# First attention of a two-layer transformer kernel: softmax per group of four units in whole operations, one break for the low exponentials, value projections and heads at other steps

## The chip, the cores and the metric

The kernel runs on eight cores of one Trainium2 chip. Each core has one batch row of 256 tokens with 128 channels and shares nothing with the others. The metric is device time in microseconds of the slowest core.

## The reference

Two layers, each `x + ga * attention(norm(x))`, then `x + gb * experts(norm(x))`, all float32. The change touches the first attention (16 heads of 64):

```python
scores = jnp.einsum('bhid,bhjd->bhij', q, k) * scale
kerple = -p * jnp.log1p(a * dist[None])
combined = jnp.concatenate([attn_t, kerple_t], axis=-1)
hdn = jax.nn.gelu(jnp.dot(combined, w1) + b1, approximate=False)
refined = jnp.dot(hdn, w2) + b2
scores = scores + kerple[None] + refined
scores = jnp.where(causal[None, None], scores, -jnp.inf)
weights = jax.nn.softmax(scores, axis=-1)
out = jnp.einsum('bhij,bhjd->bhid', weights, v)
```

So each query and key pair passes 32 numbers (16 scores, 16 distance terms) through a small two-layer net, over heads; its 16 results are added to the scores before the softmax.

## The kernel before, in words

Every engine has a program written out by hand (`block.sync`, `block.gpsimd`, `block.scalar`, `block.vector`, `block.tensor`), with semaphores between them; what stands earlier in an engine's program runs earlier, and a wait holds all behind it. There is no scheduler.

The attention goes through these stages. Norm and modulation: `Setup.load` fetches three parts of `wmod`, `Setup.pe` turns them into columns by matmuls of one column. Projections: `pe_project` for two halves of 128 tokens and four quads of heads, `dve_rope` and `pool_rope` behind each. Scores: `pe_score(h, g)`, copied out with the scale by `act_scores` and `dve_scores`.

Then the small net and the softmax. A **unit** is eight queries with all 16 heads on the 128 partitions and its keys along the free side; there are 32 units (`UNITS`), 16 in the low half of the queries and 16 in the high half, and four make a **group** (`UPG`, eight groups, with 32, 64, ... 256 keys by group). `STEPS` lists 22 steps: 0 to 5 take the low units four or two at a time, 6 to 21 one high unit each ("high step 0" to 15, `at` in the code). A step is `pe_transpose` into PSUM, copies by `act_ta` (ScalarE) and `dve_tb` (VectorE), `pe_hidden`, `act_gelu`, `pe_logits`, and `dve_logits`, which adds the table of distance and mask, writes the logits to `logits_probs` and keeps the row's maximum. TensorE transposes step n + 1 before it does the logits of step n - 1.

The softmax of a group: `dve_negate` turns the maxima round, `act_exps` runs an Exp for each unit with the maximum as bias and the row sum as by-product, `dve_weights` inverts the sums and multiplies one part of the units, `pool_weights` (GpSimd) the other. `pe_turn` transposes the weights of a group, `act_turned` or `dve_turned` copies them out by head, `pe_heads` multiplies with the values, `pe_out` projects. The values come from `pe_values`, in steps 2 to 5, copied by ScalarE (`act_values`). ScalarE needs its Exp table for the exps and its Gelu table for the steps. The exps of groups 0 to 3 run between step 5 and step 6, those of groups 4 and 5 behind step 14 (`EARLY`, `EARLY_AT`), those of 6 and 7 in the tail, among the units of the first expert layer (`TAIL_EXPS`, `TAIL_WEIGHTS`, `TAIL_TURNS`), where VectorE also does that layer's gates (`dve_gate`).

`keep_warm` is a matmul of a spare tile whose result nobody reads.

## Time and profile before

| | us |
|---|---|
| median of 3 runs (251.41 to 252.56) | 251.96 |
| the profiled execution, its own time | 253.1 |
| its span on the slowest core | 250.4 |
| TensorE busy in the span | 232.1 (93%) |
| VectorE busy | 143.6 (57%) |
| ScalarE busy | 127.8 (51%) |
| GpSimd busy | 77.5 (31%) |

The profile's chain of waits lies to 74% on TensorE, 8% on ScalarE, 7% on VectorE, 3% on a transfer. A busy share is an average over stages with different limits, so a stage is read by itself: the table of stretches gives each engine's busy time and TensorE's granted clock between two marks, 1.00 being 2.4 GHz and 0.50 1.2 GHz. The marks used are the first projection (12.63), the first hidden matmul of step 0 (27.49), the first scores of the high half (46.17), hidden of step 6 (57.22), of step 16 (82.22), of step 21 (92.64), and the heads of the high half (106.50). In the profile's rows PE is TensorE, PEld its weight load, DVE VectorE, ACT ScalarE, POOL GpSimd, SP SyncE.

### The profile page before, as it was taken

The numbers are of one execution on the slowest core, as the hardware profiler recorded it, in microseconds if no ns is written. First come the engines' busy times: TensorE is split into PE (matmuls) and PEld (weight loads), VectorE is DVE, ScalarE is ACT, GpSimd is POOL, SyncE is SP. The second block draws the span as 40 slices with busy tenths as digits, with TensorE's granted clock in tenths as the row PEclk, the third lists the DMA queues.
The fourth block names the chain that finished last, engine by engine and source line by source line (L and its number), as shares of the span: only waits on it lengthen the run. The fifth ranks groups of instructions, "written<-read, shape, count | busy, mean of one in ns | idle before, by whom it ended". The sixth has DMA issues, their size and how long they took to land.

```text
span 250.4 us, 5584 instructions; the slowest of 8 cores (247.3 to 250.4 us)
## 1 busy us (share of the span) xinstructions
PE 232.1 (93%) x1946; PEld 202.4 (81%) x1946; DVE 143.6 (57%) x606; ACT 127.8 (51%) x383; POOL 77.5 (31%) x139
## 2 busy tenths in 40 slices
PE   8598999867999999999999999999899999999995
PEld 7597865555778657999989978878798999999994
DVE  2268155471655687936797776785455444544432
ACT  6043125693349649501214663687436565565573
POOL 5449040062000120200310240145046475356431
PEclk9999679996899999999999999999999999999999
DMA  6449996392000006999400000000000000000000
GB/s 146 153 128 238 200 209 245 123 358 105 3 0 0 4 0 217 288 311 340 192 3 0 3 0 1 3 0 1 3 1 3 0 3 0 0 4 4 0 12 10
DMA packets 8219, 20.73 MB, mean 83 GB/s; under 512 B 1696, under 2 KB 6048, under 8 KB 7552
## 3 DMA queue, kind: packets, MB, share of 16 engines
q1 hardware_dynamic: 7328, 19.27, 26.3%
q10 hardware_dynamic: 864, 1.12, 1.5%
q8 instruction: 15, 0.25, 0.4%
q14 instruction: 12, 0.10, 0.1%
HBM read 17.37 MB, written 0.13 MB: 70 GB/s over the span
## 4 chain that ended last, share of the span: by engine, by line
PE 74%; ACT 8%; DVE 7%; issue 5%; DMA 3%; POOL 1%; POOLq 0%; ACTq 0%; DVEq 0%
PE bank L1188 11%; PE bank L1214 10%; PE bank L589 8%; PE bank L806 8%; PE bank L605 4%; DMA e_w<-in_wmod 3%; PE bank L451 3%; PE bank L838 3%; PE bank L126 3%; ACT logits_probs L635 3%; PE bank L561 3%; PE bank L712 2%; PE bank L133 2%; PE bank L1084 2%; PE bank L157 2%
## 5 line engine op out<-in xcount | busy, mean ns | idle before, releaser
L1198 ACT ACTIVATE scores<-bank,pars 128x128 f32<-128x128 f32 x128 | 36.5, 370 | 21.8 <-PE bank L1188 21.7
L1188 PE MATMUL bank<-scores,e_w 128*128 128x128 f32 x256 | 34.6, 278 | 0.0
L1214 PE MATMUL bank<-scores,e_w 128*128 128x128 f32 x256 | 33.9, 276 | 0.0
L181 POOL TENSOR_TENSOR rstd<-var_plus_eps,neg_half 128x1 f32<-128x1 f32 x16 | 8.9, 553 | 75.5 <-DVE var_plus_eps L176 75.5
L1188 PEld LDWEIGHTS bank<-scores,e_w 128*128 128x128 f32 x256 | 31.1, 192 | 0.5 <-POOL scores L1168 0.2
L1214 PEld LDWEIGHTS bank<-scores,e_w 128*128 128x128 f32 x256 | 31.0, 192 | 0.0
L589 PE MATMUL bank<-e_w,mlp_w 128*128 128x256 f32 (+4 forms) x88 | 23.4, 394 | 4.2 <-ACT e_w L571 3.0
L806 PE MATMUL bank<-qk,e_w 128*128 128x128 f32 (+1 forms) x192 | 26.0, 278 | 0.0
L1237 DVE SCALAR_TENSOR_TENSOR scores<-bank,pars,scores 128x128 f32<-128x128 f32 x32 | 11.2, 351 | 21.4 <-PE bank L1214 17.5
L806 PEld LDWEIGHTS bank<-qk,e_w 128*128 128x128 f32 (+1 forms) x192 | 22.9, 182 | 0.7 <-issue 0.3
L589 PEld LDWEIGHTS bank<-e_w,mlp_w 128*128 128x128 f32 x88 | 16.0, 215 | 8.7 <-issue 4.8
L571 ACT ACTIVATE e_w<-bank 64x256 f32<-64x256 f32 (+4 forms) x22 | 7.4, 337 | 29.3 <-PE bank L561 29.3
L815 ACT ACTIVATE rope_parts<-bank 128x256 f32<-128x256 f32 (+1 forms) x24 | 9.1, 379 | 25.3 <-PE bank L806 20.5
L576 DVE COPY e_w<-bank 64x256 f32<-64x256 f32 (+4 forms) x22 | 8.3, 379 | 15.8 <-PE bank L561 15.5
L647 POOL TENSOR_SCALAR logits_probs<-logits_probs,inv_row_sum 128x32 f32<-128x32 f32 (+5 forms) x14 | 7.9, 579 | 30.1 <-DVE inv_row_sum L656 30.1
L133 PE MATMUL bank<-spare 128*128 128x128 f32 x86 | 15.7, 322 | 1.0 <-DVE spare L1544 1.0
L1010 ACT ACTIVATE logits_probs<-logits_probs 128x128 f32<-128x128 f32 (+1 forms) x32 | 14.2, 444 | 3.7 <-DVE logits_probs L1000 3.7
L1026 POOL TENSOR_SCALAR logits_probs<-logits_probs 128x128 f32<-128x128 f32 (+1 forms) x9 | 7.1, 797 | 27.4 <-DVE logits_probs L1034 27.4
L133 PEld LDWEIGHTS bank<-spare 128*128 128x128 f32 x86 | 13.4, 229 | 1.7 <-DVE spare L1544 1.0
L597 ACT ACTIVATE hidden<-bank,cols 128x512 f32<-128x512 f32 (+4 forms) x22 | 13.1, 595 | 1.9 <-PE bank L589 1.9
L605 PE MATMUL bank<-hidden,mlp_w 128*64 128x256 f32 (+4 forms) x88 | 13.0, 374 | 0.5 <-ACT hidden L597 0.5
L464 DVE TENSOR_TENSOR e_w<-bank,rope 128x1024 f32<-128x1024 f32 x8 | 9.8, 1225 | 5.3 <-PE bank L451 4.9
(167 smaller groups left out, 476.7 us busy)
## 6 DMA issues: line engine op xcount, KB each, us to landing
e_w<-in_e_w SPq DMA_DIRECT2D x4, 2048.0 KB, 20.7
e_w<-in_e_w SPq DMA_DIRECT2D x4, 960.0 KB, 10.5
e_w<-kerple_shifted SPq DMA_DIRECT2D x2, 1024.0 KB, 12.7
a_w<-in_a_w SPq DMA_DIRECT2D x1, 1041.0 KB, 12.2
e_w<-in_w_qk SPq DMA_DIRECT2D x4, 256.0 KB, 8.5
e_w<-kerple_shifted SPq DMA_DIRECT2D x2, 256.0 KB, 3.9
w_v_o<-in_w_v SPq DMA_DIRECT2D x1, 512.0 KB, 6.4
w_v_o<-in_w_o SPq DMA_DIRECT2D x1, 512.0 KB, 5.0
```

What stands on the lines that cost most here:

```text
L133: pe.matmul((k.spare_ps if bank is None else bank)[:, 0:P], k.spare, k.spare, start=True, stop=True)
L464: dve.tensor_tensor(self.parts[:, g % 2], places, tables, ALU.mult).then_inc(self.rope_parts, 1)
L589: mm = pe.matmul(side_by_side(self.hid_ps[n % 2][:, a * w:a * w + w], STEPS[n]), weights, step_columns(values, STEPS[n]), start=True, stop ...
L597: act.activation(self.hid[:, n % 2, 0:2 * w], self.hid_ps[n % 2][:, 0:2 * w], ACT.Gelu, bias=self.cols[:, 3:4])\
L605: mm = pe.matmul(self.step_ps(n)[64 * half:64 * half + 64, 0:w], self.w2, self.hid[:, n % 2, half * w:half * w + w], start=False, stop=Tru ...
L806: mm = pe.matmul(self.up_place(h, u)[:, j, a, :], self.w[:, e, c0:c0 + n], self.xe[:, e, :], start=True, stop=True)
L815: act.activation(self.tanh[0:self.rows(u), at % 2], self.up_place(h, u)[:, :, 0, :], ACT.Tanh, scale=0.5)\
L1010: op = act.activation(self.probs[:, at % self.SLOTS, cols], self.masked[:, at % self.MASKED, cols], ACT.Exp, scale=-1.0, bias=self.low[:, ...
L1188: mm = pe.matmul(self.h_ps[g % self.UPS][:, P * fc:P * fc + P], self.w[:, i // HALVES, e, P * fc:P * fc + P], self.xe[:, g % self.XS, :], ...
L1198: op = act.activation(self.hid[:, g % self.HS, fc, :], self.h_ps[g % self.UPS][:, P * fc:P * fc + P], ACT.Gelu, bias=self.par(i // HALVES, ...
L1214: mm = pe.matmul(self.y_ps[g % 2][:, 0:P], self.w[:, i // HALVES, e, F1 + P * fc:F1 + P * fc + P], self.hid[:, g % self.HS, fc, :], start= ...
L1237: dve.scalar_tensor_tensor(self.tw[:, e, :], self.y_ps[g % 2][:, 0:P], self.par(i // HALVES, 2 * E1 + e), self.comb[:, i % HALVES, e, :], ...
```

## The change

**Softmax.** The maxima are kept in the order in which a group's units lie in memory (`spot`). A group's maximum is subtracted from its logits by one whole operation with two inputs, on GpSimd or, for groups 4 and 7, on VectorE (`group_shift`). `act_exps` is then one Exp for the whole group, without bias and sums. `dve_weights` sums the four rows in one `tensor_reduce`, inverts, and for groups 5 to 7 multiplies 2, 3 and 3 units in one operation; GpSimd multiplies all of groups 0 to 4 and the rest.

**The break.** The exps of groups 0 to 4 run in one break, behind the gelu of high step 4 (step 10); group 5's move to the tail.

**Moves.** The values: one projection after the high scores, one at high step 0, two at high step 5, copied by VectorE. Turns of the low half come in pairs at high steps 6 and 7; heads at 8, the output projection and the norm's mean at 9, what follows them one step later. The low scores each move one projection earlier, the last two modulation parts move from behind them into steps 0 and 1, and five spare matmuls take that place. VectorE and ScalarE each copy two heads of every quad of high scores. `wmod` part 0 moves from ScalarE's queue to SP's, the third windows ahead of `w_v`, `w_o` behind all the first layer's expert weights.

The diff, cut to its core:

```diff
...
-EARLY = (GROUPS // 2, GROUPS // 2 + 1)
-EARLY_AT = UPG * len(EARLY)
+BREAK = UPG
...
     def pe_values(self, pe, n):
         if n == 0:
             pe.wait_ge(self.v_loaded, 16)
-            pe.wait_ge(self.rope_parts, HALVES * QUADS)
+            pe.wait_ge(self.s_act, 2 * QUADS - 1)
+            pe.wait_ge(self.s_dve, QUADS - 1)
...
-    def act_values(self, act, n):
-        act.wait_ge(self.v_done, n + 1)
-        act.activation(self.v[:, n // 2, BANK * (n % 2):BANK * (n % 2 + 1)], self.proj_ps[n % 2], ACT.Copy)\
-           .then_inc(self.v_out, 1)
+    def dve_values(self, dve, n):
+        dve.wait_ge(self.v_done, n + 1)
+        dve.tensor_copy(self.v[:, n // 2, BANK * (n % 2):BANK * (n % 2 + 1)], self.proj_ps[n % 2]).then_inc(self.v_out, 1)
...
-    def dve_negate(self, dve, g):
-        units = slice(UPG * g, UPG * g + UPG)
-        dve.wait_ge(self.logit_out, UPG * (g + 1))
-        dve.tensor_scalar(self.neg[:, units], self.top[:, units], -1.0, None, ALU.mult).then_inc(self.neg_ready, 1)
...
+    SHIFTS_POOL, SHIFTS_DVE = (0, 1, 2, 3, 5, 6), (4, 7)
+    def group(self, g):
+        return step_columns(self.probs, range(UPG * g + UPG - 1, UPG * g - 1, -1))
+    def group_shift(self, eng, g):
+        keys = unit_keys(UPG * g)
+        eng.wait_ge(self.logit_out, UPG * (g + 1))
+        top = self.top[:, UPG * g:UPG * g + UPG].unsqueeze(2).broadcast_to([P, UPG, keys])
+        return eng.tensor_tensor(self.group(g), self.group(g), top, ALU.subtract)
...
     def act_exps(self, act, g):
-        act.wait_ge(self.neg_ready, g + 1)
-        for u in range(UPG * g, UPG * g + UPG):
-            off, _ = unit_columns(u)
-            cols = slice(off, off + unit_keys(u))
-            op = act.activation(self.probs[:, cols], self.probs[:, cols], ACT.Exp, bias=self.neg[:, u:u + 1],
-                                accum_out=self.tot[:, u:u + 1])
-        op.then_inc(self.exp_done, 1)
...
+        if g in self.SHIFTS_DVE:
+            act.wait_ge(self.shift_dve, self.SHIFTS_DVE.index(g) + 1)
+        else:
+            act.wait_ge(self.shift_pool, self.SHIFTS_POOL.index(g) + 1)
+        act.activation(self.group(g), self.group(g), ACT.Exp).then_inc(self.exp_done, 1)
...
+    BY_POOL = (4, 4, 4, 4, 4, 2, 1, 1)
+    DVE_GROUPS = (5, 6, 7)
+    def weigh(self, eng, g, first, end):
         eng.wait_ge(self.inv_ready, g + 1)
-        for u in units:
-            off, _ = unit_columns(u)
-            cols = slice(off, off + unit_keys(u))
-            op = eng.tensor_scalar(self.probs[:, cols], self.probs[:, cols], self.inv[:, u:u + 1], None, ALU.mult)
-        return op
-    def by_pool(self, g):
-        return 3 if g < GROUPS // 2 else int(g in self.POOL_GROUPS)
+        keys = unit_keys(UPG * g)
+        part = self.group(g)[:, first:end]
+        inv = self.inv[:, UPG * g + first:UPG * g + end].unsqueeze(2).broadcast_to([P, end - first, keys])
+        return eng.tensor_tensor(part, part, inv, ALU.mult)
...
         units = slice(UPG * g, UPG * g + UPG)
         dve.wait_ge(self.exp_done, g + 1)
+        dve.tensor_reduce(self.tot[:, units], self.group(g), AX.X, ALU.add).then_inc(self.summed, 1)
+        dve.wait_ge(self.summed, g + 1)
         dve.reciprocal(self.inv[:, units], self.tot[:, units]).then_inc(self.inv_ready, 1)
-        first = UPG * g + self.by_pool(g)
-        self.weigh(dve, g, range(first, UPG * g + UPG)).then_inc(self.probs_ready, 1)
+        if g in self.DVE_GROUPS:
+            self.weigh(dve, g, self.BY_POOL[g], UPG).then_inc(self.probs_ready, 1)
...
-        self.weigh(pool, g, range(UPG * g, UPG * g + self.by_pool(g))).then_inc(self.pool_ready, 1)
+        self.weigh(pool, g, 0, self.BY_POOL[g]).then_inc(self.pool_ready, 1)
...
         g, jb = self.TURNS[n]
-        pe.wait_ge(self.probs_ready, g + 1)
-        if g in self.POOL_GROUPS:
-            pe.wait_ge(self.pool_ready, self.POOL_GROUPS.index(g) + 1)
+        pe.wait_ge(self.pool_ready, g + 1)
+        if g in self.DVE_GROUPS:
+            pe.wait_ge(self.probs_ready, self.DVE_GROUPS.index(g) + 1)
+        if n < HALVES:
+            pe.wait_ge(self.v_out, HALVES + n + 1)
...
-    TAIL_EXPS, TAIL_WEIGHTS, TAIL_TURNS = (None, None, 0, 1), (None, None, 1, 2), (0, 1, 2, 3)
+    TAIL_EXPS, TAIL_WEIGHTS, TAIL_TURNS = (None, 0, 0, 1), (None, 0, 1, 2), (0, 1, 2, 3)
...
         sp.dma_start(k.x, d["x"]).then_inc(k.x_loaded, 16)
+        setup.load(sp, 0)
         for g in range(QUADS):
...
         a0.sp_windows(sp, 1)
+        a0.sp_windows(sp, 2)
         sp.dma_start(a0.w_v, d["w_v"]).then_inc(a0.v_loaded, 16)
-        a0.sp_windows(sp, 2)
...
-            if i == 1:
-                sp.wait_ge(a0.v_done, 2 * HALVES)
-                sp.dma_start(a0.w_o, d["w_o0"]).then_inc(a0.o_loaded, 16)
+        sp.wait_ge(a0.v_done, 2 * HALVES)
+        sp.dma_start(a0.w_o, d["w_o0"]).then_inc(a0.o_loaded, 16)
         sp.dma_start(a1.flat, d["a1_w"]).then_inc(a1.w_loaded, 16)
...
+        for g in range(GROUPS // 2):
+            a0.pool_shift(pool, g)
+        for g in range(GROUPS // 2 + 1):
+            a0.pool_weights(pool, g)
+        a0.pool_shift(pool, GROUPS // 2 + 1)
+        norms[0].pool_root(pool, AT_E0)
+        e0.r.exp(pool, 0)
+        a0.pool_shift(pool, GROUPS // 2 + 2)
+        for g in range(GROUPS // 2 + 1, GROUPS):
+            a0.pool_weights(pool, g)
+        norms[1].pool_root(pool, AT_E0)
+        e0.r.exp(pool, 1)
...
-        setup.load(act, 0)
...
-            if n >= 2:
-                a0.act_values(act, n - 2)
-        a0.act_scores(act, 1, 0)
-        a0.act_exps(act, 0)
-        a0.act_scores(act, 1, 1)
-        for g in range(1, GROUPS // 2):
-            a0.act_exps(act, g)
-        setup.act_table(act, ACT.Gelu)
...
+        for g in range(QUADS):
+            a0.act_scores(act, 1, g)
...
+            if at == BREAK + 1:
+                setup.act_table(act, ACT.Gelu)
             a0.act_gelu(act, n)
-            if n == STEPS_LOW + EARLY_AT:
-                for g in EARLY:
+            if at == BREAK:
+                for g in range(GROUPS // 2 + 1):
                     a0.act_exps(act, g)
+            if at in (BREAK + 2, BREAK + 3):
+                a0.act_turned(act, 2 * (at - BREAK - 2))
...
-        for g in range(GROUPS // 2 - 1):
-            a0.dve_negate(dve, g)
-        a0.dve_scores(dve, 0, 1)
+        a0.dve_scores(dve, 0)
         a0.dve_logits(dve, STEPS_LOW - 1)
-        a0.dve_negate(dve, GROUPS // 2 - 1)
-        a0.dve_scores(dve, 1, 1)
-        a0.dve_weights(dve, 0)
-        for g in range(2, QUADS):
-            a0.dve_scores(dve, g, 0)
-            a0.dve_scores(dve, g, 1)
-            a0.dve_weights(dve, g - 1)
+        for g in range(1, QUADS):
+            a0.dve_scores(dve, g)
...
-            if at == 0:
-                a0.dve_weights(dve, GROUPS // 2 - 1)
-            if 1 <= at <= GROUPS // 2:
-                a0.dve_turned(dve, at - 1)
-            if at == EARLY_AT:
-                for g in EARLY:
-                    a0.dve_negate(dve, g)
+            if at < HALVES:
+                a0.dve_values(dve, at)
+            if at == BREAK:
+                a0.dve_shift(dve, GROUPS // 2)
+            if at == BREAK + 1:
+                a0.dve_weights(dve, 0)
+                a0.dve_values(dve, 2)
+                a0.dve_weights(dve, 1)
+                a0.dve_weights(dve, 2)
+                a0.dve_values(dve, 3)
+                a0.dve_weights(dve, 3)
+                a0.dve_weights(dve, 4)
...
-        for g in range(EARLY[-1] + 1, GROUPS - 1):
-            a0.dve_negate(dve, g)
         a0.dve_logits(dve, len(STEPS) - 1)
-        a0.dve_negate(dve, GROUPS - 1)
-        e0.dve_xe(dve, 0, 1)
+        a0.dve_shift(dve, GROUPS - 1)
         for u in range(NU):
             for g in range(GROUPS // 2):
                 if TAIL_WEIGHTS[g] == u:
...
                 a0.dve_turned(dve, GROUPS // 2 + 5)
             e0.dve_gate(dve, 0, u)
+            if u == 0:
+                e0.dve_xe(dve, 0, 1)
             if u == NU - 2:
                 e0.dve_xe(dve, 1, 0)
             for g in (0, 1, 3):
...
                 pe.wait_ge(norms[1].normed, 1)
                 pe.wait_ge(setup.copied, 1)
-            if g >= 3:
-                a0.pe_score(pe, 0, g - 3)
+            if g >= 2:
+                a0.pe_score(pe, 0, g - 2)
         for g in range(2):
             a0.pe_project(pe, 1, g)
-            a0.pe_score(pe, 0, QUADS - 3 + g)
-        a0.pe_score(pe, 0, QUADS - 1)
-        setup.pe(pe, 1)
-        setup.pe(pe, 2)
+            a0.pe_score(pe, 0, QUADS - 2 + g)
+        keep_warm(pe, k, 5, b[3])
         a0.pe_transpose(pe, 0)
         for n in range(STEPS_LOW):
             a0.pe_hidden(pe, n)
...
                 a0.pe_transpose(pe, n + 1)
             if n < 2:
                 a0.pe_project(pe, 1, n + 2)
-            else:
-                a0.pe_values(pe, n - 2)
+                setup.pe(pe, n + 1)
             if n >= 1:
                 a0.pe_logits(pe, n - 1)
         a0.pe_score(pe, 1, 0)
...
         for g in range(1, QUADS):
             a0.pe_score(pe, 1, g)
-        pe.wait_ge(a0.s_dve, 4)
-        keep_warm(pe, k, 6, b[0])
+        a0.pe_values(pe, 0)
         a0.pe_transpose(pe, STEPS_LOW)
         for n in range(STEPS_LOW, len(STEPS)):
             at = n - STEPS_LOW
             a0.pe_hidden(pe, n)
             if n + 1 < len(STEPS):
                 a0.pe_transpose(pe, n + 1)
-            if at == 1:
-                a0.pe_turn(pe, 0)
+            if at == 0:
+                a0.pe_values(pe, 1)
+            if at == 9:
+                a0.pe_out(pe, 0)
             if at >= 1:
                 a0.pe_logits(pe, n - 1)
-            if 2 <= at <= GROUPS // 2:
-                a0.pe_turn(pe, at - 1)
-            if at == EARLY_AT:
+            if at == BREAK + 1:
+                a0.pe_values(pe, 2)
+                a0.pe_values(pe, 3)
+            if at in (BREAK + 2, BREAK + 3):
+                a0.pe_turn(pe, 2 * (at - BREAK - 2))
+                a0.pe_turn(pe, 2 * (at - BREAK - 2) + 1)
+            if at == 8:
                 a0.pe_heads(pe, 0, 0)
                 a0.pe_heads(pe, 0, 1)
-                a0.pe_out(pe, 0)
+            if at == 9:
                 pe.wait_ge(a0.x_done, 1)
                 norms[0].pe_mean(pe, AT_E0, x(0))
-            if at == 9:
+            if at == 10:
                 norms[0].pe_var(pe, AT_E0)
-            if at == 10:
+            if at == 11:
                 norms[0].pe_wide(pe, AT_E0)
-            if at == 11:
+            if at == 12:
                 e0.pe_logits(pe, 0)
             if at == 15:
                 e0.pe_wide(pe, 0, 0)
```

Three places show how the rows move. First SP, its first transfers. Before:

```order
L1392 DMA x<-in_x 128x256
L1394 DMA e_w<-in_w_qk 128x512 x4
L1395 DMA mlp_w<-in_mlp_w 128x320
L427 DMA e_w<-kerple_shifted 64x8x64 x2
L427 DMA e_w<-kerple_shifted 64x8x128 x2
L1398 DMA w_v_o<-in_w_v 128x1024
```

and in the changed kernel:

```order
L1410 DMA x<-in_x 128x256
L1328 DMA e_w<-in_wmod 128x384
L1413 DMA e_w<-in_w_qk 128x512 x4
L1414 DMA mlp_w<-in_mlp_w 128x320
L433 DMA e_w<-kerple_shifted 64x8x64 x2
L433 DMA e_w<-kerple_shifted 64x8x128 x2
```

`in_wmod` is new here; it stood second on ScalarE's queue. Second, ScalarE at the break of the changed kernel (ACTIVATE to `e_w` is a step's copy, to `hidden` its gelu, to `logits_probs` an Exp, to `scores` a turned copy):

```order
L577 ACTIVATE e_w<-bank 64x192
L603 ACTIVATE hidden<-bank,cols 128x384
L654 ACT_TABLE_LOAD
L654 ACTIVATE logits_probs<-logits_probs 128x4x32
L654 ACTIVATE logits_probs<-logits_probs 128x4x64
L654 ACTIVATE logits_probs<-logits_probs 128x4x96
L654 ACTIVATE logits_probs<-logits_probs 128x512
L654 ACTIVATE logits_probs<-logits_probs 128x4x160
L577 ACTIVATE e_w<-bank 64x192
L1316 ACT_TABLE_LOAD
L1316 ACTIVATE first_call<-first_call 128x1
L603 ACTIVATE hidden<-bank,cols 128x384
```

The copy of the step after next stands behind the five exps, and the next gelu behind the second table load; before, 16 exps of single units stood between steps 5 and 6. Third, VectorE in the tail, from the last logits on. Before:

```order
L619 ISA logits_probs,row_max<-bank,kerple_bias_mask 128x256
L619 ISA row_max 128x1
L626 TENSOR_SCALAR neg_row_max<-row_max 128x4
L786 TENSOR_TENSOR qk<-h,bank 128x512
L823 SCALAR_TENSOR_TENSOR rope_parts<-rope_parts,bank 128x256
L827 SCALAR_TENSOR_TENSOR qk<-rope_parts,bank 128x256
L702 COPY scores<-bank 128x16x32
L656 RECIPROCAL inv_row_sum<-row_sum 128x4
L647 TENSOR_SCALAR logits_probs<-logits_probs,inv_row_sum 128x224 x3
```

and in the changed kernel:

```order
L625 ISA logits_probs,row_max<-bank,kerple_bias_mask 128x256
L625 ISA row_max 128x1
L641 TENSOR_TENSOR logits_probs<-logits_probs,row_max 128x1024
L670 TENSOR_REDUCE row_sum<-logits_probs 128x4
L672 RECIPROCAL inv_row_sum<-row_sum 128x4
L665 TENSOR_TENSOR logits_probs<-logits_probs,inv_row_sum 128x2x192
L841 SCALAR_TENSOR_TENSOR rope_parts<-rope_parts,bank 128x256
L845 SCALAR_TENSOR_TENSOR qk<-rope_parts,bank 128x256
L804 TENSOR_TENSOR qk<-h,bank 128x512
L720 COPY scores<-bank 128x16x32
L670 TENSOR_REDUCE row_sum<-logits_probs 128x4
L672 RECIPROCAL inv_row_sum<-row_sum 128x4
```

The shift of group 7, the sum and the multiply of group 5 now stand ahead of the first gate (`rope_parts`) and the first turned copy (`scores`), and a sum stands ahead of each later multiply.

## Rows read from the trace of the kernel before

**Rows 1.** Table of stretches: us from:to, length, busy us (instructions) per engine, clock, DMA share, GB/s.
```profile
12.63:27.49 14.86, 13.33 (x135) 12.15 (x135) 9.79 (x11) 5.20 (x9) 9.21 (x12) 0.98 0.79 185
27.49:46.17 18.68, 17.86 (x80) 11.51 (x81) 8.69 (x61) 7.21 (x15) 2.82 (x4) 0.83 0.80 195
46.17:57.22 11.05, 7.06 (x146) 5.82 (x147) 6.52 (x28) 9.66 (x38) 4.01 (x9) 1.00 0.84 304
57.22:82.22 25.00, 23.97 (x165) 17.74 (x165) 12.62 (x49) 12.37 (x37) 1.85 (x3) 0.86 0.03 12
92.64:106.50 13.86, 13.07 (x105) 11.17 (x105) 11.48 (x37) 9.73 (x28) 2.08 (x2) 1.00 0.76 231
106.50:250.40 143.90, 138.70 (x1228) 129.56 (x1227) 83.48 (x365) 72.98 (x240) 48.82 (x89) 1.00 0.11 39
```

**Rows 2.** Chain of waits, 1 to 57 us: start, length, engine and line.
```profile
1.16 8.32 DMA e_w<-in_wmod
...
23.74 0.73 PE bank L496 x16
24.47 2.10 PE bank L1317 x18
...
42.14 0.86 PE bank L527 x2
...
46.17 1.21 PE bank L496 x32
...
51.13 4.30 ACT logits_probs L635 x24
55.44 1.28 ACT L1298
```

**Rows 3.** Source line 1394, the four transfers of w_qk.
```profile
L1394 SPq DMA_DIRECT2D e_w<-in_w_qk x4: 414/426/614, 1.2 to 2.6; - x4
...
DMA to landing us min/median/max: 4.4/8.5/9.0
```

**Rows 4.** Timeline: start, length, engine, line, operation, [idle before <- releaser].
```profile
9.61 1.41 PE L1317 MATMUL bank<-silu_c,e_w 128*128 128x1 f32 x6 [2.82 <-DMA e_w<-in_wmod]
...
23.96 1.09 DVE L409 SCALAR_TENSOR_TENSOR kerple_bias_mask<-kerple_bias_mask,cols,e_w 128x504 f32<-128x504 f32 x1
...
24.47 1.17 POOL L473 TENSOR_TENSOR qk<-e_w 128x256 f32<-128x256 f32 x1
...
40.79 1.13 PE L589 MATMUL bank<-e_w,mlp_w 128*128 128x256 f32 x4
...
43.41 1.13 PE L589 MATMUL bank<-e_w,mlp_w 128*128 128x256 f32 x4
...
57.22 0.94 PE L589 MATMUL bank<-e_w,mlp_w 128*128 128x160 f32 x4 [2.50 <-ACT e_w L571]
...
65.40 0.71 PE L589 MATMUL bank<-e_w,mlp_w 128*128 128x160 f32 x4
...
66.78 0.66 PE L674 MATMUL bank<-cols,logits_probs 128*128 128x128 f32 x4
...
70.87 0.89 PE L589 MATMUL bank<-e_w,mlp_w 128*128 128x192 f32 x4
...
72.57 0.89 PE L589 MATMUL bank<-e_w,mlp_w 128*128 128x192 f32 x4
```

**Rows 5.** Table of stretches of 1 us, the second behind the wait.
```profile
58.00:59.00 1.00, 0.62 (x3) 0.18 (x1) 0.33 (x1) 0.34 (x2) 0.00 (x0) 0.50 0.14 47
```

**Rows 6.** Groups by line and shape: count | busy us, mean ns | idle before.
```profile
L473 POOL TENSOR_TENSOR qk<-e_w 128x256 f32<-128x256 f32 x8 | 6.3, 782 | 0.0
...
L464 DVE TENSOR_TENSOR e_w<-bank,rope 128x1024 f32<-128x1024 f32 x8 | 9.8, 1225 | 5.3 <-PE bank L451 4.9 <-POOL qk L473 0.2
...
L406 DVE TENSOR_SCALAR kerple_bias_mask<-kerple_bias_mask,softplus 128x504 f32<-128x504 f32 x1 | 0.5, 473 | 0.0
...
L635 ACT ACTIVATE logits_probs<-logits_probs,neg_row_max 128x256 f32<-128x256 f32 x4 | 2.0, 502 | 0.0
...
L635 ACT ACTIVATE logits_probs<-logits_probs,neg_row_max 128x32 f32<-128x32 f32 x4 | 1.2, 309 | 0.0
```

More of the change, by code:

```diff
@@ L78, in step_columns, with spot @@
     return a[:, off:off + len(units) * width].rearrange("p (u w) -> p u w", w=width)[:, :, 0:unit_keys(units[0])]
+def spot(u):
+    at = UPG * (u // UPG) + UPG - 1 - u % UPG
+    return slice(at, at + 1)
 def side_by_side(a, units):
@@ L325, in __init__ @@
         self.probs = k.probs_place
-        self.top, self.neg, self.tot, self.inv, self.wait_cell = (
-            k.sb(n, [P, UNITS]) for n in ("row_max", "neg_row_max", "row_sum", "inv_row_sum", "wait_cell"))
+        self.top, self.tot, self.inv, self.wait_cell = (
+            k.sb(n, [P, UNITS]) for n in ("row_max", "row_sum", "inv_row_sum", "wait_cell"))
         self.add_tab, self.mix_tab = k.sb("kerple_bias_mask", [P, SPAN]), k.sb("kerple_shifted", [P, SPAN])
@@ L347, in __init__ @@
         (self.t_done, self.ta_out, self.tb_out, self.hid_done, self.gelu_done, self.logit_done, self.logit_out,
-         self.neg_ready) = (sem(f"a0_{n}") for n in ("t", "ta_out", "tb_out", "hid", "gelu", "logit", "logit_out", "neg"))
+         self.shift_pool, self.shift_dve, self.summed) = (sem(f"a0_{n}") for n in (
+             "t", "ta_out", "tb_out", "hid", "gelu", "logit", "logit_out", "shift_pool", "shift_dve", "summed"))
         (self.exp_done, self.inv_ready, self.probs_ready, self.pool_ready, self.turn_done, self.turn_even, self.turn_odd, self.pv_done, self.o_low,
@@ L556, in pe_transpose @@
         if n == STEPS_LOW:
-            pe.wait_ge(self.s_act, QUADS + 2)
-            pe.wait_ge(self.s_dve, 6)
+            pe.wait_ge(self.s_act, 2 * QUADS)
+            pe.wait_ge(self.s_dve, QUADS)
         since(pe, self.logit_out, sum(len(s) for s in STEPS[:max(0, n + 1 - len(self.t_ps))]))
@@ L640 @@
-    POOL_GROUPS = tuple(g for g in range(GROUPS) if g not in EARLY)
-    def weigh(self, eng, g, units):
-        eng.wait_ge(self.inv_ready, g + 1)
-        for u in units:
-            off, _ = unit_columns(u)
-            cols = slice(off, off + unit_keys(u))
-            op = eng.tensor_scalar(self.probs[:, cols], self.probs[:, cols], self.inv[:, u:u + 1], None, ALU.mult)
-        return op
-    def by_pool(self, g):
-        return 3 if g < GROUPS // 2 else int(g in self.POOL_GROUPS)
+                                     self.top[:, spot(u)]).then_inc(self.logit_out, 1)
@@ new lines, with pool_shift @@
+    SHIFTS_POOL, SHIFTS_DVE = (0, 1, 2, 3, 5, 6), (4, 7)
[6 more added lines that the diff above has]
+        return eng.tensor_tensor(self.group(g), self.group(g), top, ALU.subtract)
+    def pool_shift(self, pool, g):
+        self.group_shift(pool, g).then_inc(self.shift_pool, 1)
@@ L1435, in _ @@
                 a0.pool_rope(pool, h, g)
-        for h in range(HALVES):
-            for g in a0.POOL_GROUPS:
-                if g * HALVES // GROUPS == h:
-                    a0.pool_weights(pool, g)
-            norms[h].pool_root(pool, AT_E0)
-            e0.r.exp(pool, h)
+        for g in range(GROUPS // 2):
[10 more added lines that the diff above has]
+        e0.r.exp(pool, 1)
         norms[0].pool_root(pool, AT_A1)
@@ L1618, in _ @@
                 norms[0].dve_square(dve, AT_E0, hx(0))
-            if at == 9:
+            if at == 10:
                 norms[0].dve_eps(dve, AT_E0)
-            if at - EARLY_AT - 4 in range(len(EARLY)):
-                a0.dve_weights(dve, EARLY[at - EARLY_AT - 4])
-            if at == 10:
+            if at == 11:
                 norms[0].dve_scale(dve, AT_E0, hx(0))
                 norms[0].dve_modulate(dve, AT_E0, hx(0), 0, 3)
-            if at == 11:
+            if at == 12:
                 e0.dve_route(dve, 0)
```

20 lines of the change are left out of this document (13 added, 7 removed).

## The prediction

> **What bounds the kernel now.** I read the table of stretches first. Up to 106.50 us the first attention runs; what follows is untouched, so its 143.9 us only shift. In every stretch shown but one TensorE is busy about nine tenths of the time or more [rows 1]; the exception is 46.17 to 57.22, where TensorE has 7.06 us of work in 11.05 and ScalarE 9.66: there the softmax of the low half runs alone, and the chain of waits shows its exps as one piece of 4.30 us, with a table load of 1.28 behind them [rows 2]. Two stretches have a mean granted clock of 0.83 and 0.86, so a part of each ran at 1.2 GHz. Then the chain of waits: its first piece is a transfer, the 8.32 us of the first modulation weights, and TensorE idles 2.82 us for it [rows 2, 4]. At 24.47 it holds 2.10 us of one-column modulation passes, which delay the first transposes. Last come the timeline and the groups, for prices [rows 4, 6].
>
> The sum is made against the profiled execution: span 250.4 us, its own time 253.1, 1.1 above the median of 251.96. I carry differences over to the median.
>
> **Start, -2.8.** The 192 KB of wmod part 0 move from ScalarE's queue to SP's, behind x and ahead of the four 256 KB blocks of w_qk. The earliest of those blocks stood in that place before and landed 1.2 + 4.4 = 5.6 us into the span [rows 3], so wmod should land before TensorE asks for it (9.61 - 2.82 = 6.8), and the idle 2.82 goes. What is late next: w_qk, now 192 KB behind. The last block landed by 2.6 + 9.0 = 11.6; the first projection, at 12.63 before [rows 1], will want the first block at 9.8. I expect it in time, and rope, no longer behind wmod on ScalarE's queue, earlier. The other modulation parts are issued earlier too, and cost nothing, since nothing waits for them until step 2.
>
> **To the first hidden matmul, -1.1.** The 18 passes (2.10 [rows 2]) leave; five spare matmuls, some 1.3, come. The scores of the low half each move one projection earlier, so that the last, at 23.74, comes up to 0.7 sooner. VectorE's mask table (0.473 and 1.09 [rows 4, 6]) then stands ahead of its first copy of a step, so I take 1.1 of a possible 1.5.
>
> **Low steps, -3.5.** The four value projections (0.86 each in the chain [rows 2]) leave steps 2 to 5, with ScalarE's four copies. Such a step took 43.41 - 40.79 = 2.62; a later one without extras 72.57 - 70.87 = 1.70 [rows 4], with wider tiles about 1.9. Four times 0.7, and 0.7 for the last copy, which the scores waited for. Steps 0 and 1 get the 18 passes (+2.1), but should lose the 1.2 GHz stretch: (1 - 0.83) x 18.68 x 2 = 6.4 us at half rate [rows 1], worth 0 to 3.2; I take 2.1, so even.
>
> **The break between halves, -3.3.** Exps, negates and table loads leave. What remains is a chain: four quads of scores at 1.21 [rows 2], about 0.9 between the first two, since the second needs the last low logits, one value projection (0.86), which stands where TensorE would wait for the last score copies, and about 1.1 for transposes and their copies: 7.7 against 11.05. The shifts of groups 0 to 3 are on GpSimd, which has 4.01 us of work here; the third input of the next steps, the table windows, now loads ahead of w_v.
>
> **Steps 6 to 15, with the new break, +3.0.** The price of the slow clock there: from 57.22 to 65.40 pass 8.18 us for three steps and two turns, which are 3 x 1.70 + 2 x 0.66 = 6.4 at full rate [rows 4]; so 1.8, which goes, and the turns, two and two, pack better (-0.4). Three value projections come (+2.1, half of one in a gap), and the output now waits for a step's logits on VectorE before the mean (+0.5). The break itself: ScalarE loads a table (1.28), does five whole exps and loads Gelu's. Per element an Exp costs (502 - 309) / 224 = 0.86 ns with 0.28 fixed [rows 6], so 128, 256, 384, 512 and 640 columns take 3.05, and all 5.8 with the second load. TensorE has some 2.9 of work meanwhile; it waits about 1.4 for the copy of step 12 behind the exps, 0.7 for the Gelu behind the load, and 0.5 for VectorE, whose five sums, five reciprocals and two value copies stand ahead of step 13's copy. Together +2.6.
>
> The multiplies of groups 0 to 4 on GpSimd, at 782 ns for 256 columns about 6 us, lie under this, as GpSimd has 1.85 of work in 25 [rows 1]. w_o now follows all expert weights, and waits for the last value projection; it is wanted some 12 us after that. Behind it wait only weights of the second layer.
>
> **Steps 16 to 21, -0.8.** The Gelu load behind the old second break leaves (1.28, of which TensorE had some work under it), and so do the multiplies of groups 4 and 5 on VectorE.
>
> **Tail, +3.7.** VectorE now does group 7's shift and the sums of groups 5 to 7, at no overlap: 1024 columns took 1.225 [rows 6], so 1.04 ns each and 0.16 fixed; the shift is 1.23, the sums of 768, 896 and 1024 columns 3.28. The multiplies (384, 672, 768 columns: 2.4) come out even with the six of groups 6 and 7 before, one per unit. Less two negates, plus a reciprocal and hops: +4.4. Below, a sum could go at the rate of an operation with a column (473 ns for 504): 1.1 less; above, at that of row 23.96, 1.089 for 504: 3 more. I take the rate of 1024, nearest in form. VectorE idles 13.86 - 11.48 = 2.4 us there, perhaps a third usable: +3.7, before the heads at 106.50, which need all turned blocks.
>
> Sum: -2.8 - 1.1 - 3.5 - 3.3 + 3.0 - 0.8 + 3.7 = -4.8, so **247.2 us** by the median (248.3 for a run like the profiled one).
>
> **Rivals.** *The clock falls anyway.* In the break TensorE idles 2.6 us in two pieces; before, it ran at 0.50 in 58 to 59 [rows 5], after a wait of 2.50 [rows 4]. For it: the idle is as long. Against: two matmul groups lie between. It costs 1.8, or up to 2.5 in steps 0 and 1 instead: 249.0 to 249.7. Chance 0.22.
>
> *The projections wait for w_qk.* If the first block comes as late as the last did (11.6), 1.8 of the start are lost: 249.0. Against: the bytes are the same. Chance 0.08.
>
> *VectorE and GpSimd get in each other's way, slower.* At 23.96 VectorE's 504 columns from two SBUF tiles took 1.089, where its rate gives 0.68, a factor of 1.6; GpSimd's 256 beside it 1.17 instead of 0.78 [rows 4, 6]. The new shifts and multiplies on both engines read two SBUF tensors. If all new VectorE work (6.9 in the tail, 3.6 in the break) took 1.6 times as long, that is +6.3, and the longer idle would bring the slow clock, +1.8: +3.3 in all, 255.3 us. It decides from a factor of 1.4 (10.5 x 0.41 + 1.8 - 4.8 = 1.3, half a per cent). Against: GpSimd's part of each late group is short. Chance 0.12.
>
> The Trainium skill's GPSIMD Engine Reference, in its Key points, says that the engine shares its SBUF interfaces with VectorE, and that VectorE instructions with two SBUF inputs contend. Row 23.96 agrees, with its 1.6. Read strictly, the sums, with one input, would be spared: by that rule the factor falls on 1.23 + 2.4 + 0.83 = 4.5 us alone, at most +2.7, and the sum would be -2.1, 249.9.
>
> **Chances and range.** My forecast 0.50, the rivals 0.42, mixtures 0.08. A measurement of this kernel can tell about 0.5%, 1.3 us, from no change. Faster than 250.7: forecast, clock and w_qk (0.80), less 0.08 for two of them at once: 0.72. Same 0.14, slower 0.14. Low end: steps packing as tightly as the 1.70 ones (-0.7), +2.4 in steps 6 to 15 and cheap sums (-1.1): 244.8. High end: the clock and w_qk together, 247.2 + 2.5 + 1.8: 251.5.
>
> **What would show it.** Right: wmod's wait out of the chain, first projection near 9.8; hidden 0 near 23.6; no 0.50 clock after the start; scores to first high hidden under 8 us; one idle gap on TensorE of 1.4 at high step 6; sums on VectorE near 1.0 to 1.2 us each, turned copies ending 3 to 4 us later than before after the last logits. Wrong: a clock of 0.50 in the break; sums or shifts at twice the rate taken; a wait for w_qk at 10 us.

## The result

The changed kernel takes 244.28 us by the median, against 252.04 for the kernel before on the same chip: a ratio of 0.968, 95% interval 0.964 to 0.971. Forecast were 247.2 and a range from 244.8 to 251.5. The direction was right, the gain came out at 7.8 us instead of 4.8, and the time lies below the range.

### The profile page after: what moved, and what is told of

Read it like the earlier page. It is cut to its first block, busy times and chain, and to the rows that moved or that the text cites. A ratio compares the mean times of both kernels' runs of the same rounds, so it can differ in the third digit from the quotient of the medians.

```text
span 241.0 us, 5509 instructions; the slowest of 8 cores (239.8 to 241.0 us)
## 1 busy us (share of the span) xinstructions
PE 224.7 (93%) x1944; PEld 195.9 (81%) x1944; DVE 148.3 (62%) x593; ACT 117.3 (49%) x325; POOL 83.4 (35%) x139
## 4 chain that ended last, share of the span: by engine, by line
PE 75%; DVE 10%; issue 6%; POOL 4%; ACT 4%; POOLq 0%; DVEq 0%
PE bank L1206 11%; PE bank L1232 10%; PE bank L824 8%; PE bank L595 7%; PE bank L611 4%; PE bank L131 3%; PE bank L856 3%; PE bank L138 3%; PE bank L457 3%; PE bank L502 3%; PE bank L162 2%; PE bank L730 2%; PE bank L1102 2%; PE bank L567 2%; PE bank L1071 2%
## 5 line engine op out<-in xcount | busy, mean ns | idle before, releaser
L595 PE MATMUL bank<-e_w,mlp_w 128*128 128x256 f32 (+4 forms) x88 | 20.7, 357 | 3.0 <-DVE e_w L582 1.6
L595 PEld LDWEIGHTS bank<-e_w,mlp_w 128*128 128x128 f32 x88 | 14.1, 189 | 8.1 <-ACT e_w L577 5.3
L665 POOL TENSOR_TENSOR logits_probs<-logits_probs,inv_row_sum 128x256 f32<-128x256 f32 (+5 forms) x8 | 7.9, 992 | 26.8 <-DVE inv_row_sum L672 26.8
L138 PE MATMUL bank<-spare 128*128 128x128 f32 x84 | 14.4, 308 | 1.0 <-DVE spare L1566 1.0
L582 DVE COPY e_w<-bank 64x256 f32<-64x256 f32 (+4 forms) x22 | 8.3, 379 | 10.1 <-PE bank L567 9.7
L138 PEld LDWEIGHTS bank<-spare 128*128 128x128 f32 x84 | 12.3, 215 | 1.7 <-DVE spare L1566 1.0
```

The lines of the kernel that those rows point to most:

```text
L138: pe.matmul((k.spare_ps if bank is None else bank)[:, 0:P], k.spare, k.spare, start=True, stop=True)
L595: mm = pe.matmul(side_by_side(self.hid_ps[n % 2][:, a * w:a * w + w], STEPS[n]), weights, step_columns(values, STEPS[n]), start=True, stop ...
```

## The profile after

The profiled execution took 243.51 us with a span of 241.0. First the table of stretches on its slowest core, core 5, cut at the same marks as [rows 1], with steps 6 to 15 from 44.10 on:

```profile
core 5: us, PE busy (x) PEld busy (x) DVE busy (x) ACT busy (x) POOL busy (x), PEclk, DMA share, GB/s
8.48:22.18 13.70, 12.26 (x128) 10.93 (x127) 10.11 (x13) 5.47 (x9) 10.27 (x13) 0.88 0.85 190
22.18:36.33 14.15, 13.37 (x91) 9.86 (x91) 9.54 (x59) 4.70 (x11) 4.72 (x8) 1.00 1.03 257
36.33:44.10 7.77, 6.33 (x138) 4.69 (x137) 4.07 (x18) 2.89 (x6) 1.04 (x1) 1.00 0.90 319
44.10:70.22 26.12, 23.76 (x168) 17.05 (x169) 16.80 (x57) 13.72 (x30) 5.55 (x6) 1.00 0.19 65
70.22:79.63 9.41, 9.41 (x57) 6.23 (x56) 5.82 (x27) 4.20 (x10) 3.48 (x4) 1.00 0.01 3
79.63:96.59 16.96, 13.73 (x106) 11.26 (x104) 15.61 (x37) 8.96 (x15) 4.53 (x4) 1.00 0.81 247
96.59:241.00 144.41, 138.74 (x1228) 129.54 (x1227) 83.49 (x365) 72.99 (x240) 48.81 (x89) 1.00 0.09 32
```

The granted clock is 1.00 from the first hidden matmul on, on all eight cores, where two stretches had 0.83 and 0.86. Ahead of it three cores, the slowest among them, have 0.88 and take 13.69 us from the first projection to the first hidden matmul; the other five have 1.00 and take 12.85. In the tail VectorE is busy 15.61 of 16.96 us; there it is now the bound.

Spans and mean clocks of the cores, three of the kernel before and then two of the changed one:

```profile
core 0: 247.9 us, clock 0.958
core 3: 250.4 us, clock 0.973
core 6: 247.3 us, clock 0.958
```

```profile
core 3: 239.9 us, clock 1.000
core 5: 241.0 us, clock 0.992
```

The prediction read core 3 of the kernel before, the slowest. It had the best mean clock of the eight; the others had 0.957 to 0.965, and in steps 6 to 15 0.81 or 0.82 against its 0.86, so they lost more there to 1.2 GHz than the core that was read. The table therefore takes the marks from the timeline of every core. Lengths of the stages in us, the median of eight cores, and the same for experiment e3 (below), the kernel before with the passes moved and spare matmuls in the idle time:

| stage | predicted | before (core 3) | after | difference | e3 |
|---|---|---|---|---|---|
| to the first projection | -2.8 | 9.65 (12.63) | 8.30 | -1.4 | 8.91 |
| to hidden of step 0 | -1.1 | 15.35 (14.86) | 12.85 | -2.5 | 14.08 |
| low steps | -3.5 | 18.05 (18.68) | 14.16 | -3.9 | 17.16 |
| between the halves | -3.3 | 11.05 (11.05) | 7.72 | -3.3 | 11.05 |
| steps 6 to 15 | +3.0 | 26.37 (25.00) | 26.12 | -0.3 | 22.31 |
| steps 16 to 21 | -0.8 | 10.41 (10.42) | 9.41 | -1.0 | 10.42 |
| tail, to the heads | +3.7 | 13.86 (13.86) | 16.96 | +3.1 | 13.86 |
| the rest | 0 | 143.94 (143.90) | 144.44 | +0.5 | 143.94 |

The differences add up to -8.8, more than the 7.8 of the time: the table has medians of the cores, and the time goes by the slowest core.

The new break: the timeline of TensorE, with what it waits for, and ScalarE's five exps.

```profile
53.95 1.98 PE L534 MATMUL bank<-w_v_o,h 128*128 128x512 f32 x4
56.42 0.92 PE L595 MATMUL bank<-e_w,mlp_w 128*128 128x192 f32 x4 [0.49 <-ACT e_w L577]
...
58.41 0.55 PE L611 MATMUL bank<-hidden,mlp_w 128*64 128x192 f32 x4 [0.76 <-ACT hidden L603]
...
53.98 2.17 ACT L654 ACTIVATE logits_probs<-logits_probs 128x128 f32<-128x128 f32 x5
```

The two idle pieces, 0.49 for the step's copy behind the exps and 0.76 for the gelu behind the second table load, make 1.25 where 2.6 were forecast, and the clock holds. The tail, on VectorE, then on GpSimd with one of TensorE's turns:

```profile
83.01 1.23 DVE L641 TENSOR_TENSOR logits_probs<-logits_probs,row_max 128x1024 f32<-128x1024 f32 x1
84.15 0.94 DVE L670 TENSOR_REDUCE row_sum<-logits_probs 128x4 f32<-128x768 f32 x1
...
85.35 0.56 DVE L665 TENSOR_TENSOR logits_probs<-logits_probs,inv_row_sum 128x384 f32<-128x384 f32 x1
...
87.81 1.08 DVE L670 TENSOR_REDUCE row_sum<-logits_probs 128x4 f32<-128x896 f32 x1
...
89.13 0.86 DVE L665 TENSOR_TENSOR logits_probs<-logits_probs,inv_row_sum 128x672 f32<-128x672 f32 x1
...
91.29 1.21 DVE L670 TENSOR_REDUCE row_sum<-logits_probs 128x4 f32<-128x1024 f32 x1
...
92.75 0.96 DVE L665 TENSOR_TENSOR logits_probs<-logits_probs,inv_row_sum 128x768 f32<-128x768 f32 x1
```

```profile
85.39 1.20 POOL L665 TENSOR_TENSOR logits_probs<-logits_probs,inv_row_sum 128x384 f32<-128x384 f32 x1 [5.04 <-DVE inv_row_sum L672]
89.17 1.23 POOL L665 TENSOR_TENSOR logits_probs<-logits_probs,inv_row_sum 128x224 f32<-128x224 f32 x1 [2.59 <-DVE inv_row_sum L672]
92.79 1.38 POOL L665 TENSOR_TENSOR logits_probs<-logits_probs,inv_row_sum 128x256 f32<-128x256 f32 x1 [2.39 <-DVE inv_row_sum L672]
...
94.23 1.09 PE L692 MATMUL bank<-cols,logits_probs 128*128 128x128 f32 x8 [0.74 <-POOL logits_probs L665]
```

Shift and sums have the lengths that were forecast: 1.23, and 3.23 together against 3.28. GpSimd's part of each group ends 0.68, 0.41 and 0.46 behind VectorE's part, and TensorE's turns wait for it, by 0.59, 0.47 and 0.74.

## The experiments

Two theories for the 3 us that the prediction lacks: the clock was priced too low, or the break and the start were priced too badly. Rivals stand in each expectation. Ratios are to the kernel before on the same chip.

**e3, the kernel before with the clock held.**

```diff
-        setup.pe(pe, 1)
-        setup.pe(pe, 2)
+        keep_warm(pe, k, 5, b[3])
...
                 a0.pe_project(pe, 1, n + 2)
+                setup.pe(pe, n + 1)
...
         a0.pe_transpose(pe, STEPS_LOW)
+        keep_warm(pe, k, 9, b[0])
```

> The kernel before, with the passes moved into steps 0 and 1, five spare matmuls in their place, and nine spare matmuls in the idle 2.5 us ahead of high step 0; nothing else. Clock theory: no 0.50 clock from 20 us on, steps 6 to 9 take about 7.5 us together where they took 10.1 to 11.7, steps 0 and 1 about 6.3 where they took 6.3 to 7.4: 3.5 to 5 less in all, 247 to 248.5, so half and more of the whole gain of the change. Rival: these steps are paced by ScalarE's copies and gelus and the clock is worth what the prediction took or less: -1.8 or less, 250 or more.

Measured: 245.15 us, ratio 0.9715 (0.968 to 0.975). The gain is larger than was expected, and the intervals cannot tell the time from the changed kernel's. Steps 6 to 15 on core 0 of the kernel before, then the stretches of e3 on its core 3:

```profile
53.07:79.67 26.60, 25.57 (x164) 19.14 (x165) 12.61 (x49) 12.39 (x37) 1.86 (x3) 0.81 0.02 6
```

```profile
24.32:41.48 17.16, 16.83 (x99) 11.06 (x99) 8.94 (x61) 7.21 (x15) 2.82 (x4) 1.00 0.96 233
41.48:52.52 11.04, 9.26 (x164) 7.89 (x165) 6.51 (x28) 9.66 (x38) 4.01 (x9) 1.00 0.87 230
52.52:74.83 22.31, 21.28 (x165) 16.10 (x165) 12.62 (x49) 12.38 (x37) 1.86 (x3) 1.00 0.13 50
```

The break between the halves is as long as before (11.04); the nine spare matmuls, 18 records in the profile, only fill what TensorE idled. Yet steps 6 to 15 fall to 22.31. On core 0, 0.81 over 26.60 us means (1 - 0.81) x 26.60 x 2 = 10.1 us at 1.2 GHz, and 4.3 us are gained. The hidden matmuls of steps 6 to 9 of e3:

```profile
52.52 0.78 PE L589 MATMUL bank<-e_w,mlp_w 128*128 128x160 f32 x4 [0.29 <-issue]
54.05 0.78 PE L589 MATMUL bank<-e_w,mlp_w 128*128 128x160 f32 x4 [0.47 <-ACT e_w L571]
56.06 0.81 PE L589 MATMUL bank<-e_w,mlp_w 128*128 128x160 f32 x4
58.02 0.71 PE L589 MATMUL bank<-e_w,mlp_w 128*128 128x160 f32 x4
```

Three steps with two turns take 58.02 - 52.52 = 5.50 at full rate, not 6.4: a step of 160 keys takes 54.05 - 52.52 = 1.53, and a turn adds less than 0.5.

**e9, of these edits the nine spare matmuls alone.**

```diff
         a0.pe_transpose(pe, STEPS_LOW)
+        keep_warm(pe, k, 9, b[0])
```

> The kernel before with nothing but the nine spare matmuls in the idle 2.5 us ahead of high step 0. Theory: the second 1.2 GHz stretch begins with that idle time, so it goes, and steps 6 to 15 take 22.3 us (25.0 to 26.6 before), while the stretch about step 0 stays, with the passes: about 4 less, 248. Rival: one 1.2 GHz stretch brings the next; with the first left in place the second stays too in most cores, and the time falls by less than 2.

Measured: 247.44, ratio 0.982 (0.977 to 0.987). Its slowest core keeps the slow clock about step 0 and has none behind the break:

```profile
24.74:43.58 18.84, 18.01 (x81) 11.67 (x81) 8.70 (x61) 7.21 (x15) 2.81 (x4) 0.82 0.76 190
43.58:54.62 11.04, 9.26 (x164) 7.89 (x165) 6.50 (x28) 9.66 (x38) 4.01 (x9) 1.00 0.84 309
54.62:76.93 22.31, 21.28 (x164) 16.10 (x165) 12.61 (x49) 12.38 (x37) 1.85 (x3) 1.00 0.03 12
```

So the idle 2.5 us bring the second slow stretch by themselves. The first stays on all eight cores while the passes stand in a row (0.82 to 0.90 in the low steps), and in e3 it is gone from all eight; the two stretches are apart. Whether moving the passes or the five spare matmuls in their place did it was not tried singly.

**e2, the passes back in the changed kernel.**

```diff
-        keep_warm(pe, k, 5, b[3])
+        setup.pe(pe, 1)
+        setup.pe(pe, 2)
...
-                setup.pe(pe, n + 1)
```

> The changed kernel with the 18 one-column modulation passes back ahead of the first transposes, in place of the five spare matmuls. Clock theory: a stretch of about 6 us at a granted clock of 0.50 comes back about step 0, so steps 0 and 1 take some 7 us together (6.3 with the passes inside), and the first hidden matmul comes 0.8 later: +1.5 to +2, about 246. Rival, without the clock: 0.8 later at first, but steps 0 and 1 lose the passes (about 2): -1.2, about 243.

Measured: 249.69, ratio 0.988 (0.983 to 0.994), some 5 more than the changed kernel and more than either theory. The slow clock about step 0 is back (0.79 to 0.88 in the low steps on all eight cores). By the medians of the cores the way to the first hidden matmul is 0.8 longer and the low steps are 0.2 longer, although the passes left them. The rest is a new wait, 1.3 by the median: in the high scores TensorE stops in the middle of a quad, where the program has no wait. The timeline of core 3, which was the slowest (247.2):

```profile
40.45 1.84 PE L502 MATMUL bank<-qk 32*128 32x128 f32 x56 [0.76 <-DVE row_max L625]
44.20 1.41 PE L502 MATMUL bank<-qk 32*128 32x128 f32 x40 [1.91 <-issue]
```

On core 3, and on no other, the clock fell again there, and steps 6 to 15 took 27.77 instead of 26.12. Seven of the eight cores stop, each time ahead of the same matmul. The transfers point to the fetch of the program itself: on these seven a 16 KB transfer of the kind "instruction" starts at 39.10 to 41.67, and TensorE goes on 2.2 to 2.5 later each time; on core 4, which does not stop, that transfer started at 35.68. No run tried it. So this run does not price the first slow stretch cleanly.

**e10, the start alone.** The kernel before with one load moved.

```diff
         sp.dma_start(k.x, d["x"]).then_inc(k.x_loaded, 16)
+        setup.load(sp, 0)
...
-        setup.load(act, 0)
```

> The kernel before with nothing but wmod part 0 second on SP's queue. The prediction's term: -2.8, 249.2, first projection at 9.8 on the core that had 12.6. Theory from the runs so far (first projection at a median of 8.3 to 9.3 with wmod there, 8.6 to 9.7 without): the transfer costs the slowest core 0.5 to 1.5 and the median core nothing that can be told from chance, so -0.3 to -1.2, 251 to 251.7.

Measured: 251.71, ratio 0.998 (0.995 to 1.001): not to be told from no change.

**e1, the same load moved back in the changed kernel.**

> The changed kernel with wmod part 0 back on ScalarE's queue. Theory: the transfer's place is worth its full price. The first projection starts at about 9.7 us by the median of the cores and up to 12.6 on the worst one, where it was 8.3 and 8.6, and the time rises by 1.4 to 4, to 245.7 to 248. Rival: the start was bound by the norm and w_qk anyway and cores differ by chance; then the first projection stays at 8.2 to 8.6 and the time at 244.3 within 0.5.

Measured: 245.15, ratio 0.972 (0.967 to 0.976). The first projection starts at 8.61 by the median and 10.18 at worst, where runs with the load on SP had medians from 8.30 to 9.41 and 10.52 at worst. The transfer's place is worth about 1 us or less. On two of eight cores the clock fell behind the break (mean 0.60 from 60 to 63 us on core 1), and steps 6 to 15 took 27.9. TensorE's idle pieces in the break were 0.66 and 0.76 on all eight cores, the first a little longer than the changed kernel's 0.49, so the rival "the clock falls anyway" is close by.

**e4 and e8, the price of the break.** e4 leaves out the softmax of groups 0 to 4: a one-column copy stands in place of each of the five exps, and the second load is gone.

```diff
+        if g <= GROUPS // 2:
+            cell = self.group(g)[:, :, 0:1]
+            act.activation(cell, cell, ACT.Copy).then_inc(self.exp_done, 1)
+            return
```

> The changed kernel without the five whole exps of the break and its second table load (the softmax of groups 0 to 4 is left out: a one-column copy stands for each exp). It prices the break. Theory from the trace after: TensorE idles 0.49 and 0.76 us for it, so -1.25, 243.0, and steps 11 and 12 take 3.6 and 2.6 us. Rival, the price of the prediction: -2.6, 241.7.

Measured: 244.63; steps 6 to 15 stay at 26.12. Both expectations missed. TensorE now idles later, and VectorE shows why:

```profile
62.28 0.89 PE L595 MATMUL bank<-e_w,mlp_w 128*128 128x192 f32 x4 [1.39 <-issue]
```

```profile
60.79 0.79 DVE L674 TENSOR_REDUCE row_sum<-logits_probs 128x4 f32<-128x640 f32 x1
...
61.82 0.36 DVE L582 COPY e_w<-bank 64x192 f32<-64x192 f32 x1
```

The copy of step 13 stands behind the sums and value copies and ends at 62.18. In the changed kernel VectorE's chain was as long: on core 0 that copy ended at 59.30 and the hidden matmul of step 13 began at 59.43, behind TensorE's own work. e8 replaces the five sums by a constant as well:

```diff
+        if g <= GROUPS // 2:
+            dve.memset(self.tot[:, units], 1.0e35).then_inc(self.summed, 1)
```

> The changed kernel without the five exps, the second table load and the five sums of groups 0 to 4 (their softmax is left out; a constant stands for each sum). Without the exps alone steps 11 to 13 took 9.85 us, as long as with them. Theory: two chains of equal length bound the break, ScalarE's exps with two table loads and VectorE's sums with two value copies; with both gone steps 11 to 13 take 8.4 to 8.7, 1.2 to 1.5 less. Rival: TensorE's own work and the turns bound them; no difference again.

Measured: 242.9; steps 11 to 13 take 8.23 instead of 9.86. Two chains of nearly equal length, one on ScalarE and one on VectorE, bound the break, which costs 1.6, not the sum of both. The sums alone were not taken out.

**e7, e5, e6, the tail.** e7 gives the last shift to GpSimd:

```diff
-    SHIFTS_POOL, SHIFTS_DVE = (0, 1, 2, 3, 5, 6), (4, 7)
+    SHIFTS_POOL, SHIFTS_DVE = (0, 1, 2, 3, 5, 6, 7), (4,)
```

> The changed kernel with group 7's shift on GpSimd instead of VectorE. Theory (VectorE's own work is the tail's price, and the engines do not slow each other much): VectorE starts on the sums 1.22 us earlier, but must wait for group 5's exps, so 0.7 to 1.2 less in the tail, 16.0 or so, 243.3. Rival (contention): GpSimd's shift of 1024 columns slows VectorE's sum and multiply beside it, each by a factor of 1.4 or more, and the time does not fall.

Measured: 244.58; the tail is 16.46, 0.5 shorter: VectorE now waits 0.67 for group 5's exps. Its sum beside GpSimd's shift took 0.95, as before. The 0.5 does not show in the time.

e5 takes groups 5 to 7 back to an Exp per unit with bias and sum, as in the kernel before:

```diff
+            for u in range(UPG * g, UPG * g + UPG):
...
+                op = act.activation(self.probs[:, cols], self.probs[:, cols], ACT.Exp, bias=self.neg[:, spot(u)],
+                                    accum_out=self.tot[:, spot(u)])
```

> The changed kernel with groups 5 to 7 as before the change: an Exp for each unit with the maximum as bias and the row sum as by-product, no shift and no sum on VectorE, while the multiply stays a whole operation. Theory: the tail's 3.1 us are VectorE's shift (1.22) and sums (0.94, 1.07, 1.21), 4.4 in all; the stretch from step 21 to the heads falls from 16.96 to 13.9 to 14.8 us, and the time by 2 to 3, to about 241.5 to 242. Rival: ScalarE, with 12 unit exps for three whole ones (about 3 us more), becomes the bound: 16 to 17 us, 244.

Measured: 244.01. The tail is 15.85 on three cores and 17.3 on five. ScalarE's twelve unit exps now stand ahead of its turned copies; TensorE waits 1.29 and 1.00 on all eight cores, and on five of them the clock falls. The tail of core 6, its slowest, first the timeline and then a stretch behind the two waits:

```profile
87.97 0.63 PE L708 MATMUL bank<-cols,logits_probs 128*128 128x128 f32 x4 [1.29 <-ACT scores L731]
89.60 1.09 PE L708 MATMUL bank<-cols,logits_probs 128*128 128x128 f32 x4 [1.00 <-DVE scores L736]
...
90.00:97.51 7.51, 7.51 (x56) 7.39 (x54) 5.46 (x12) 2.73 (x7) 2.24 (x2) 0.81 1.00 292
```

e6 does the same for groups 6 and 7 only:

> As the last one, but group 5 keeps its whole Exp and its sum; only groups 6 and 7 go by unit. Theory (VectorE bounds the tail): 3.5 of the 4.4 us leave VectorE, 0.94 more than in the last run stays: 14.8 to 15.6 us in the tail. Rival (ScalarE bounds it): ScalarE has 0.9 less to do than in the last run, so this one is the faster of the two.

Measured: 242.45, ratio 0.963 (0.958 to 0.969), the tail 14.84 on all cores, with no slow clock in it. VectorE and ScalarE share the work here (12.44 and 10.74 us), and TensorE waits 0.32 and 1.00 where it waited 1.29 and 1.00 in e5:

```profile
79.55:94.38 14.83, 13.23 (x106) 11.19 (x104) 12.44 (x36) 10.74 (x29) 3.81 (x3) 1.00 0.86 234
```

**e11, e6 with a lighter break.** The sums of groups 3 and 4 go a step later, and value projection 1 from high step 0 to step 5.

> The version with groups 6 and 7 by unit (242.45), and in the break the sums of groups 3 and 4 one step later and one more value projection (three in a row, none at high step 0). Theory: VectorE no longer stands ahead of step 13's copy, and TensorE fills 0.49 of its idle time, so steps 6 to 13 lose 0.4 to 0.6: 242.0. Rival: three value copies on VectorE hold the copies of steps 12 and 13 up, and the steps get no shorter.

Measured: 242.14, ratio 0.961 (0.956 to 0.966); steps 6 to 15 take 25.96, 0.16 less. The expectation missed; of the time this cannot be told from e6. Both have a lower median than either kernel. The interval of e6 overlaps that of the changed kernel; what it gains in the tail, 2.1 us, is read from the stretches.

## Why the prediction missed

**The step that failed** is the price of the slow clock. The prediction took 1.8 for steps 6 to 15 and called steps 0 and 1 even. By its own prices the edit of e3 is worth -0.8 (18 passes out, five spare matmuls in), 0 and -1.8, so -2.6; measured are 7.2 of 252 (ratio 0.9715), or 6.3 by the table without the start, as 1.3, 0.9 and 4.1 in the three stages. Two mistakes in steps 6 to 15: the price was read on the core with the least slow time there (2.7 by e3 on core 3, 4.1 by the median), and the full-rate time was put together from 1.70, a step of 192 keys, and 0.66 for a turn, where these steps have 160 keys and take 1.53, with less than 0.5 for a turn (rows of e3). That the clock is the cause is shown for these steps: e9 fills the idle time with work that nobody reads, changes nothing else, and brings 22.3 us on every core.

**Start, -2.8**: failed too, the other way. 12.63 was one core's; the eight cores stood between 8.38 and 12.63, and the move alone is worth 0.5 by e10, with an interval from a gain of 1.2 to a loss of 0.3. The wait in the chain [rows 2] was real on the core that was slowest. w_qk, the second rival, cost 0.28 on core 2 of the profiled run after.

**To the first hidden matmul, -1.1**: -2.5, of which e3's edits bring 1.3. **Low steps, -3.5**: -3.9; e3's edits bring 0.9; the rest, -3.0, goes with the value projections that left, which no run took by itself. **Between the halves, -3.3**: right, 7.72 against 7.7.

**Steps 6 to 15, +3.0**: -0.3. Beside the clock (-4.1), +3.8 remain of +4.8. The break was taken as a sum of three waits, 2.6; it is the longer of two chains, 1.6 (e8). Its five exps were priced at 3.05, from Exps that also make a row sum, and took 2.17. The wait for x came, 0.87 ahead of the mean where it was 0.44, but steps 14 and 15, with heads, output and mean, take 8.02 together where they took 8.03, so the 0.5 does not show in them. **Steps 16 to 21, -0.8**: -1.0.

**Tail, +3.7**: +3.1, mis-sized a little; VectorE's rates were right, and its work bounds the tail, as e6 shows: with the shift and two sums off VectorE, 2.1 come back. That each turn also waits for GpSimd's part, held up by VectorE's (last section), was not in the forecast. The +0.5 in the rest was not foreseen; it is gone (143.96 in e7) where the last shift leaves VectorE, and how was not followed.

**Contention**, the slower rival, did not happen to VectorE's new work: its multiplies of 384, 672 and 768 columns took 0.56, 0.86 and 0.96, each 0.16 and 1.04 ns per column, beside GpSimd's.

What the change itself is worth beyond the clock cannot be told from nothing (244.28 and 245.15 for e3, ratios with overlapping intervals). By the medians of the table it is 1.8 less than e3, with 0.6 of that in the start: it gives back in the tail and the break what it saves in the low steps and between the halves.

## What to carry to other kernels

Read the granted clock of every core, not of the slowest alone, and look at what TensorE did ahead of each slow stretch; spare matmuls in an idle gap that others end cost nothing and brought 4.5 us of 252 here. Two engines that hold up the same step cost the longer of their chains; with chains of nearly equal length, relieving ScalarE alone showed nothing (e4), and relieving both showed 1.6 (e8). When a softmax goes to whole operations, sums and shifts move from ScalarE to the engine that adds them: take that form where VectorE waits, and the row sum as a by-product of the Exp where it is the bound, group by group.
